# Attention block with one shared key/value head: the six denominator matmuls of a group move from between scores to behind weighted sums

**Trace summary.** One profiled execution on the slowest core, in us unless ns is written; L12 is line 12 of the kernel. 1 busy time (PEld: TensorE's weight loads), 2 busy tenths in 40 slices (PEclk: granted clock), 3 DMA queues, 4 the chain that ended last, 5 costly groups with the idle time before them and its releaser, 6 DMA issues.

```text
span 1258.8 us, 18485 instructions
## 1 busy us (share of the span) xinstructions
PE 1150.9 (91%) x5856; PEld 575.7 (46%) x5856; DVE 930.8 (74%) x1002; ACT 710.8 (56%) x1273; POOL 791.5 (63%) x231
## 2 busy tenths in 40 slices
PE   6988989898989999998989898989898989888996
PEld 6973534344443434343434343434343434334884
DVE  6988667778786868686868686868686868546776
ACT  5530656555656565565556565656565656574564
POOL 2360667677776767676768676867676858652443
PEclk9985899999999999999999999999999999999999
DMA  4310000010101010101010101010101010005541
GB/s 140 107 52 5 21 7 20 1 26 1 26 1 26 0 26 0 26 0 26 0 26 0 26 0 27 0 26 0 27 0 26 0 26 1 1 1 170 169 147 50
DMA packets 35981, 38.89 MB, mean 31 GB/s; under 512 B 4560, under 2 KB 21584, under 8 KB 35920
## 3 DMA queue, kind: packets, MB, share of 16 engines
q1 hardware_dynamic: 35920, 38.23, 10.5%
HBM read 12.78 MB, written 4.19 MB: 13 GB/s over the span
## 4 chain that ended last, share of the span: by engine, by line
PE 67%; DVE 17%; issue 10%; POOL 2%; ACT 1%; DMA 1%; SPq 0%; DVEq 0%; POOLq 0%; ACTq 0%
PE s_ps L865 19%; PE mx_ps L809 16%; PE o_ps L874 16%; PE mx_ps L791 8%; DVE max_part L632 7%; PE den_ps L885 6%; DVE neg_parts L690 5%; DVE rden L698 4%; PE s_ps L781 1%; PE mx_ps L865 1%; POOL o_t L460 1%; PE o_ps L781 1%; DVE o_sb L703 1%; DMA x_in<-x 0%; PE mx_ps L854 0%
## 5 line engine op out<-in xcount | busy, mean ns | idle before, releaser
L632 DVE TENSOR_REDUCE max_part<-mx_ps 128x1 f32<-128x1024 f32 x502 | 588.3, 1218 | 244.4 <-PE mx_ps L809 244.3
L567 ACT ACTIVATE probs<-s_ps 128x512 f32<-128x512 f32 x960 | 544.1, 597 | 348.1 <-PE s_ps L865 323.0
L299 POOL TENSOR_TENSOR chunk_sum<-probs 128x2048 f32<-128x2048 f32 x93 | 425.0, 4570 | 325.4 <-ACT probs L567 229.7
L865 PE MATMUL s_ps<-q_op,k_op 98*128 98x512 f32 x980 | 402.4, 454 | 3.9 <-DMA q_op<-neg_t 2.9
L809 PE MATMUL mx_ps<-k_op,q_op 96*128 96x512 f32 x1004 | 326.3, 418 | 19.8 <-DVE max_part L632 18.9
L865 PEld LDWEIGHTS s_ps<-q_op,k_op 98*128 98x128 f32 x980 | 179.5, 196 | 306.9 <-ACT probs L567 245.6
L304 POOL TENSOR_TENSOR chunk_sum<-chunk_sum,probs 128x2048 f32<-128x2048 f32 x62 | 287.4, 4636 | 9.0 <-POOL chunk_sum L299 5.9
L874 PE MATMUL o_ps<-probs,v_sb 128*32 128x512 f32 x2048 | 283.7, 634 | 1.2 <-ACT o_sb L533 1.2
L809 PEld LDWEIGHTS mx_ps<-k_op,q_op 96*128 96x128 f32 x1004 | 188.9, 196 | 94.1 <-DVE max_part L632 59.5
L885 PE MATMUL den_ps<-chunk_sum,ones 128*32 128x512 f32 x768 | 112.7, 662 | 2.4 <-POOL chunk_sum L304 2.4
L874 PEld LDWEIGHTS o_ps<-probs,v_sb 128*32 128x32 f32 x2048 | 43.4, 111 | 107.0 <-issue 73.6
(11 more groups left out here) (79 smaller groups left out, 817.5 us busy)
## 6 DMA issues: line engine op xcount, KB each, us to landing
q_op<-q_hi SPq DMA_DIRECT2D x128, 64.0 KB, 2.0
x_in<-x SPq DMA_DIRECT2D x16, 256.0 KB, 2.7
q_op<-q_lo SPq DMA_DIRECT2D x64, 64.0 KB, 2.0
att_t<-q_hi SPq DMA_DIRECT2D x16, 256.0 KB, 3.2
att_t<-q_lo SPq DMA_DIRECT2D x16, 256.0 KB, 3.3
xe_in<-x SPq DMA_DIRECT2D x16, 256.0 KB, 2.7
out<-o_t SPq DMA_DIRECT2D x16, 256.0 KB, 2.2
wqkv<-w_qkv_t SPq DMA_DIRECT2D x4, 288.0 KB, 4.5
```

The costliest lines, as they stand in the source:

```text
L299: first = on.tensor_tensor(at, probs[:, ring[0], :], probs[:, ring[1], :], ALU.add)
L567: nc.scalar.activation(probs[:, i % PRING, h * QB:(h + 1) * QB], s_ps[:, h % 2, :], ACT.Exp, scale=SCALE).then_inc(exp_done, 1)
L632: nc.vector.tensor_reduce(max_part[:, h * UT + u, keys:keys + 1], unit_room(g, k), AX.X, ALU.max).then_inc(mx_reduced, 1)
L865: nc.tensor.matmul(dst, k_op[:, c * P:(c + 1) * P], q_op[:, b, h, :], start=True, stop=True).then_inc(qk_done, 1)
```

**Old kernel.**

| | before |
|---|---|
| time, median of 3 runs | 1262.97 us (1260.8 to 1262.97) |
| profiled execution, first to last instruction | 1258.8 us |
| profiled execution, own time | not listed apart from the three runs above |
| TensorE busy | 1150.9 us, 91% |
| VectorE busy | 930.8 us, 74% |
| GpSimd busy | 791.5 us, 63% |
| ScalarE busy | 710.8 us, 56% |
| mean granted TensorE clock | 0.943 |
| totals on TensorE (line 885) | 768 instructions, 112.7 us |
| waits of TensorE for VectorE, 300 to 1100 us: turn of the maxima / max units | 42.6 us in 13 / 15.1 us in 24 |

**Computes.**

```python
h = layernorm(x)
q, k, v = split(h @ w_attn.T, [512, 544])        # q: 16 heads of 32; k, v: one head of 32
q, k = rotary(q), rotary(k)
scores = einsum('bhqd,bkd->bhqk', q, k) * 32 ** -0.5
out = einsum('bhqk,bkd->bhqd', softmax(scores), v)
x = x + layernorm(out @ w_out.T)
x = x + layernorm(layernorm(x) @ (weight * scale_weight[:, None]).T + bias)
```

**Change tried.** Only the strings change. Each `t` now stands directly behind a `w`; the total numbers one to six are taken in the order of the strings, as before. Two totals of a group are still issued in the next group's steps 0 to 3 (then in steps 0 and 3, now in 0 and 1); the other four were in steps 5, 11, 14 and 15 and are now in steps 4, 8, 11 and 14. The order of `s`, `u` and `w` among themselves is the same.

```diff
-STEPS = ("wsstss", "uusswsusu", "swsusus", "wssuustsu",
-         "suswss", "uusstssw", "sswss", "uusswss",
-         "uusswsus", "uswsusus", "wsususs", "ustsususw",
-         "sususwus", "sususwsu", "sustssw", "sstssw")
+STEPS = ("wtssss", "uusswtsusu", "swsusus", "wssuussu",
+         "suswtss", "uussssw", "sswss", "uusswss",
+         "uusswtsus", "uswsusus", "wsususs", "ususswt",
+         "sususwus", "sususwsu", "sussswt", "ssssw")
```

More of the change, by code:

```diff
@@ L53 @@
 assert SUM_ENDS[-1] == KC - 1 and SUMS % 2 == 0
-STEPS = ("wsstss", "uusswsusu", "swsusus", "wssuustsu",
-         "suswss", "uusstssw", "sswss", "uusswss",
-         "uusswsus", "uswsusus", "wsususs", "ustsususw",
-         "sususwus", "sususwsu", "sustssw", "sstssw")
+STEPS = ("wtssss", "uusswtsusu", "swsusus", "wssuussu",
+         "suswtss", "uussssw", "sswss", "uusswss",
+         "uusswtsus", "uswsusus", "wsususs", "ussususwt",
+         "sususwus", "sususwsu", "sussswt", "ssssw")
 UNITS = [step.count("u") for step in STEPS]
```

**Predicted.** TensorE was taken to run steadily, stopping only for VectorE. Delays of 0.8 + 0.8 = 1.6 us a group, less half a microsecond bound otherwise, times 15, gave about +16 us: 1279 us, range 1256 to 1293.

**Effect.** The kernel needs nearly the same time, 0.44% more.

The changed kernel takes 1269.66 us (median of 16 runs, 1262.3 to 1272.03) against 1262.82 us: ratio 1.0044, 95% interval 1.0028 to 1.006, so 0.3 to 0.6% slower. The string of step 11 in the changed kernel is `ussususwt`; where the diff above has `ususswt`, one `s` and one `u` are missing. Over its runs the mean granted TensorE clock goes from 0.955 (1272.03 us) to 0.963 (1262.3 us); the profiled execution had 0.957 and took 1269.52 us.

The account below looks back on a forecast made before the run.

Parts of the forecast that it names:

- the stop of 3.27 us before the turn: TensorE before the turn of the maxima: said to stop only for VectorE, 3.27 us in each steady group.
- the total in step 14: Total moved to step 14, before the turn: said to stay free; no cost was added for it.
- the total in step 4: New group's first total, moved from step 5: held back for its chunk sum, about 1 us of stall, mostly hidden under VectorE work.
- The reciprocal later by 0.8 us a group: Total now in step 1 holds back first max units by about 1.0 us, so VectorE reaches its reciprocal 0.8 us later.
- three late totals: Totals said to go from steps 15, 0 and 3 to 0 and 1; the one after the turn had covered waiting for ScalarE.
- One more total before the last max unit, 0.8 us a group: Two totals (steps 8, 11) instead of one on TensorE's path: 1.0 us more less 0.2 us of switch.
- Switches saved, 0.19 us each: Operand switches on TensorE: about 0.19 us saved six times in 16 groups, 18 us if every total sat on its path.
- half a microsecond for which it had no row: Deduction from the 1.6 us a group: less half a microsecond for what is bound otherwise.
- The way named in which it would end faster: VectorE's chain has unseen slack and step-4 total finds its sum done: 18 us of switches come off, 1245 us; faster 0.22.

**Why the forecast had the direction and not the size.**

The forecast was 1279 us, 16 us more than before, and the change cost 6.8 us (1269.66 against 1262.82 us). Three operations of VectorE are spoken of below. The cast copies the 128x16 negated maxima of the next group, and TensorE turns them behind it, after step 14. The multiply applies the inverted denominators of the old group to its weighted sums (128x512), and the reciprocal in front of it inverts them. A fall is a stretch in which TensorE's granted clock is 1.2 GHz and not 2.4 GHz.

- **The main cause.** Where a group runs at 2.4 GHz throughout and the cast does not wait, the change makes it 4.0 us longer (62.55 against 58.53 us): scores wait for ScalarE, the multiply waits 1.39 us longer for GpSimd, and one more total stands before the last max unit. In the kernels as they were timed, nearly all of that came back in two ways that no term of the forecast held. GpSimd's sum starts earlier against VectorE's cast, so that the cast waits 1.7 us less for it and also covers 0.4 us of the total before the turn; and TensorE's clock falls less often. With the cast's operand moved from SBUF to PSUM the cast takes 0.17 us in both kernels, nothing can be given back there, and the change costs 65.8 us (1243.32 against 1177.5 us); about 4 us of that are more falls (8 of 14 groups against 4).
- **The step that failed** is that the stop of 3.27 us before the turn was taken as a fixed time of VectorE, in which the total in step 14 is free. It was a wait: the cast needs 0.18 us of its 3.95 us. GpSimd's sum of chunks 12 and 13 had waited for its buffer until the total in step 14 (idle 3.09 us, ended by that total) and so started only 0.6 us before the cast. With that total moved to step 11 the sum starts on ScalarE's exponential, 2.33 us before the cast; the cast takes 2.25 us, and the stop falls to 1.21 us. With the totals of steps 4 to 15 moved and the two late ones left, the cast also took 2.26 us; with the late ones alone moved it stayed at 3.95 us.
- **The same wait the other way, also left out.** For the total in step 4 the forecast expected TensorE to stop for about 1 us, mostly hidden; TensorE stopped there for 0.1 us. The price came elsewhere: the total delays scores, exponentials and GpSimd's next sum, and VectorE's multiply (0.69 us with GpSimd idle), which waits for the sum that runs beside it, takes 4.37 instead of 3.02 us. With this one total moved, in the kernel whose cast does not wait, the multiply took 4.09 instead of 3.01 us, a group without a fall 1.1 us longer, and the kernel 28.8 us longer; with the late totals alone moved the multiply took 3.22 us.
- **The reciprocal later by 0.8 us a group.** With the late totals alone moved, the stretch from the turn to the reciprocal grew by 1.1 us; the whole change delays it by 1.1 us too (0.62 + 0.49) where the clock and the cast are alike. Right in kind, a little too small. The forecast counts three late totals, those of steps 15, 0 and 3; the one of step 15 is not among those that now stand in steps 0 and 1, but went in front of the turn, to step 14.
- **One more total before the last max unit, 0.8 us a group.** Right in kind, too small: the stretch from multiply to negation grew by 1.13 us at equal clock. With the three last totals alone moved, in the kernel whose cast does not wait, the kernel took 34.7 us more, in part because 13 of 14 groups then had a fall, against 4.
- **Switches saved, 0.19 us each.** Too small: a total behind a weighted sum also takes 0.86 us instead of 0.99 us, so 0.32 us in all. It did not help: TensorE now waits 18.9 us for ScalarE, in 49 scores between 300 and 1100 us, where no such wait was listed before, since totals between scores had covered the exponentials. The forecast named this for the turn alone and gave it no price.
- **The clock, left out.** Most falls cost about 1.5 us (groups of 58.53 and 60.04 us in one kernel); two in the changed kernel lasted longer and cost 4.5 us each (68.3 against 63.83 us). From the second turn to the last, 14 groups took 908.4 us before and 913.8 us changed. At 2.4 GHz throughout they would be 14 x 62.0 (65.06 less two falls, an estimate) and 14 x 63.83: 25 us more for the change, of which fewer falls give back 20 us. Against the 14 x 4.0 = 56 us of the main cause, the cast's part of what came back is then about 31 us (an estimate). What lies before these groups took 183.3 instead of 182.5 us, and what follows them 170.6 instead of 167.9 us.

That the forecast missed by no more than about 9 us was luck. Its 1.1 us a group (1.6 less half a microsecond for which it had no row) stands against 4.0 us of cost, and the two things that gave most of this back were in no term of it.

The way named in which it would end faster (slack in VectorE's chain, all switches saved) did not come about: with the strings of steps 4 to 15 alone the kernel took 1261.63 us, no difference that can be told, and what paid there for the later max units and the longer multiply was the cast (2.26 us instead of 3.95 us), not slack.

Left open: what decides whether the clock falls behind a stop of about 1 us. In some groups it does and in others of the same kernel it does not, and the 9.7 us by which the times of the changed kernel spread go with the granted clock (0.963 at 1262.3 us, 0.955 at 1272.03 us).

**What to carry to other kernels.**

Compare an operation's mean with its minimum, or with its size, before its time is taken as work: of the 3.95 us of a cast of 128x16 elements, 3.8 us were a wait that the profile books as busy. Where VectorE operations wait for GpSimd in this way, a move of work on TensorE that shifts GpSimd's start also moves the waits, so price them, or take them out first; here one operand in PSUM took 6.8% off the kernel's time. Filler between dependent operations is not free to move: it may be what covers another engine's latency.

**What the runs showed of the hardware.**

VectorE's cast of the maxima and its multiply of two SBUF operands, when they met a running GpSimd sum, ended with that sum and not at a rate shared with it: casts that take 0.18 us alone lasted 2.25 and 3.95 us and ended 0.03 us behind the sum in both kernels, multiplies that take 0.69 us alone lasted 3.02 and 4.37 us and ended 0.55 us behind it. The reciprocal, with one input, took 3.34 us in every group although a sum ran beside part of it. The same cast out of PSUM, and the subtraction with one operand in PSUM, took 0.17 us while the sum ran.

TensorE's clock went to 1.2 GHz in 12 of 14 groups behind stops of 0.87 and 0.40 us close together in the kernel before, in 4 of 14 behind almost the same stops (0.84 and 0.40 us) with the maxima in PSUM, in 13 of 14 behind these (0.84 and 0.40 us) when the last three totals of the group were moved as well, and in none behind 0.87 and 0.40 us with the late totals alone moved. So the length of the stop alone does not decide it.
